# Last tile table built among the first tiles; three of four groups summed among the last tiles

### What does this kernel compute?

```python
probs = softmax(h_flat @ router_w)              # 2048 tokens, 128 wide
gates, idx = top_k(probs, 2)
gates = gates / gates.sum(-1, keepdims=True)
hid  = relu(einsum('nd,edf->nef', h_flat, exp_w1) + exp_b1)   # 8 experts, 512 wide
eout = einsum('nef,efd->ned', hid, exp_w2) + exp_b2
y    = einsum('ned,ne->nd', eout, combine)      # the two gated results of a token
return x + y
```

### What was edited?

The third table's steps move into the first two tiles of the loop, and the first transpositions and copies stand around the last group's ranks. Tiles that already hold nothing but finished groups (`early`) are numbered before those that became usable only with the last group (`late`), so that after 31 tiles every result of groups 0 to 2 has been made. Their `y` is loaded when these 31 tiles have been scattered; group 0 is added within tiles 36 and 37, groups 1 and 2 after the last tile, and ScalarE issues their stores. Group 3 is loaded, added and stored when all tiles are out. The filler matmuls behind the last ranks are gone. ScalarE waits for the region ends behind the first two tiles' activations.

```diff
@@ -50,6 +52,7 @@
 
 STAGES = [(G // 2, 0, full_after(G // 2 * N)), (G - 1, full_after(G // 2 * N), full_after((G - 1) * N)),
           (G, full_after((G - 1) * N), TILES)]
+EARLY = (2 * (G - 1) * N + E * (P - 1)) // P
 ROW = D + 2
 NW, NX, NY = 6, 12, 12
 LN_EPS, T_EPS, SOFTPLUS_EPS = 1e-5, 1e-8, 1e-8
@@ -200,6 +203,11 @@
         nth = [sb(f"nth{n}", [P, 1]) for n in range(len(STAGES))]
         taken = [sb(f"taken{n}", [P, 1]) for n in range(len(STAGES))]
         free = [sb(f"free{n}", [P, 1]) for n in range(len(STAGES))]
+        early = sb("early", [P, 1])
+        late = sb("late", [P, 1])
+        early_b = sb("early_b", [P, 1], BF16)
+        late_b = sb("late_b", [P, 1], BF16)
+        nth_late = sb("nth_late", [P, 1])
         pick = [sb(f"pick{n}", [P, t1 - t0]) for n, (_, t0, t1) in enumerate(STAGES)]
         table = sb("table", [1, TILES, 2], I32)
         blank = sb("blank", [P, ROW])
@@ -235,7 +243,7 @@
         def rank_ps(g):
             return bB[:, g * (TI + 1) * E:(g + 1) * (TI + 1) * E].rearrange("p (i e) -> p i e", e=E)
 
-        nth_ps = bB[:, 290:291]
+        nth_ps, nth_late_ps = bB[:, 290:291], bB[:, 291:292]
 
         def table_ps(n, which):
             _, t0, t1 = STAGES[n]
@@ -281,6 +289,12 @@
             if value > 0:
                 eng.wait_ge(s, value)
 
+        y_v = ys.rearrange("(g c p h k) d -> g p c (h k d)", g=G, c=GB, h=H, k=2)
+        out_v = out.rearrange("(g c) (p h) d -> g p c (h d)", g=G, h=H)
+
+        def x1_v(g):
+            return x1[:, g].rearrange("p (c h) d -> p c (h d)", h=H)
+
         block = ctx.enter_context(nc.Block())
 
         @block.sync
@@ -313,15 +327,18 @@
                 for j in range(t0, t1):
                     fetch(j)
 
+            def load_y(g):
+                sp.dma_start(y[:, g].rearrange("p c h k d -> p c (h k d)"), y_v[g]).then_inc(ld_y[g], 16)
+
+            for i in range(NY):
+                sp.wait_ge(sent[i], 16 * len(range(i, EARLY, NY)))
+            for g in range(G - 1):
+                load_y(g)
             for i in range(NY):
                 sp.wait_ge(sent[i], 16 * len(range(i, TILES, NY)))
-            y_v = ys.rearrange("(g c p h k) d -> g p c (h k d)", g=G, c=GB, h=H, k=2)
-            out_v = out.rearrange("(g c) (p h) d -> g p c (h d)", g=G, h=H)
-            for g in range(G):
-                sp.dma_start(y[:, g].rearrange("p c h k d -> p c (h k d)"), y_v[g]).then_inc(ld_y[g], 16)
-            for g in range(G):
-                sp.wait_ge(out_done, g + 1)
-                sp.dma_start(out_v[g], x1[:, g].rearrange("p (c h) d -> p c (h d)", h=H)).then_inc(stored, 16)
+            load_y(G - 1)
+            sp.wait_ge(out_done, G)
+            sp.dma_start(out_v[G - 1], x1_v(G - 1)).then_inc(stored, 16)
             sp.wait_ge(stored, 16 * G)
 
         @block.gpsimd
@@ -499,14 +516,18 @@
                     sc.activation(act_t[j % 2][:, f, :], zb[j % 2][:, f * P:(f + 1) * P], ACT.Relu,
                                   bias=b1[:, f:f + 1]).then_inc(act_a, 1)
 
-            act.wait_ge(tail_done, 1)
             relu(0)
             for j in range(TILES):
                 if j + 1 < TILES:
                     relu(j + 1)
+                if j == 0:
+                    act.wait_ge(tail_done, 1)
                 if j < E:
                     begin = act.value_load(tail[0:1, j:j + 1], min_val=j * REGION, max_val=j * REGION + TOK)
                     act.dma_start(rows.rearrange("q p c -> (q p) c")[bass.ds(begin, P)], blank[:, :]).then_inc(blanked, 16)
+            for g in range(G - 1):
+                act.wait_ge(out_done, g + 1)
+                act.dma_start(out_v[g], x1_v(g)).then_inc(stored, 16)
 
         @block.vector
         def _(dve):
@@ -660,12 +681,22 @@
                     link(v.tensor_scalar(used[n][:, :], held[n][:, :], limit, None, ALU.is_ge))
                 else:
                     link(v.tensor_scalar(used[n][:, :], held[n][:, :], limit, free[n - 1][:, 0:1], ALU.is_ge, ALU.mult))
-                v.tensor_copy(used_b[n][:, :], used[n][:, :]).then_inc(used_done, 1)
+                if g < G:
+                    v.tensor_copy(used_b[n][:, :], used[n][:, :]).then_inc(used_done, 1)
+                else:
+                    link(v.tensor_scalar(early[:, :], held[n - 1][:, :], limit, free[n - 1][:, 0:1], ALU.is_ge, ALU.mult))
+                    link(v.tensor_tensor(late[:, :], used[n][:, :], early[:, :], ALU.subtract))
+                    v.tensor_copy(early_b[:, :], early[:, :])
+                    v.tensor_copy(late_b[:, :], late[:, :]).then_inc(used_done, 1)
 
             def table_pick(n):
                 g, t0, t1 = STAGES[n]
                 dve.wait_ge(nth_done, n + 1)
-                link(v.tensor_copy(nth[n][:, :], nth_ps))
+                if g < G:
+                    link(v.tensor_copy(nth[n][:, :], nth_ps))
+                else:
+                    link(v.tensor_scalar(nth_late[:, :], nth_late_ps, late[:, 0:1], None, ALU.mult))
+                    link(v.scalar_tensor_tensor(nth[n][:, :], nth_ps, early[:, 0:1], nth_late[:, :], ALU.mult, ALU.add))
                 v.tensor_scalar(pick[n][:, :], iota_t[:, 0:t1 - t0], nth[n][:, 0:1], used[n][:, 0:1], ALU.is_equal, ALU.mult)\
                  .then_inc(pick_done, 1)
                 if g < G:
@@ -730,11 +761,6 @@
             style_affine(3)
             table_pick(1)
             table_out(1)
-            choose(3)
-            place(3)
-            table_used(2)
-            table_pick(2)
-            table_out(2)
 
             def take_hT(j):
                 dve.wait_ge(rowT_done, j + 1)
@@ -752,20 +778,35 @@
                 need(dve, sent[j % NY], 16 * (j // NY))
                 v.tensor_scalar(ysb[j % NY][:, :], yb2[j % 2][:, :], xrow[j % NX][:, D + 1:D + 2], None, ALU.mult).then_inc(ysb_done, 1)
 
+            def add_y(g, k):
+                mine = y[:, g, :, :, k, :].rearrange("p c h d -> p (c h) d")
+                if k == 0:
+                    dve.wait_ge(ld_y[g], 16)
+                    v.tensor_tensor(x1[:, g], x1[:, g], mine, ALU.add).then_inc(sum_done, 1)
+                else:
+                    dve.wait_ge(sum_done, g + 1)
+                    v.tensor_tensor(x1[:, g], x1[:, g], mine, ALU.add).then_inc(out_done, 1)
+
+            choose(3)
             take_hT(0)
+            place(3)
             take_hT(1)
+            table_used(2)
             for j in range(TILES):
                 if j + 2 < TILES:
                     take_hT(j + 2)
                 take_y(j)
                 gated(j)
-
-            for g in range(G):
-                dve.wait_ge(ld_y[g], 16)
-                yk = [y[:, g, :, :, k, :].rearrange("p c h d -> p (c h) d") for k in range(2)]
-                v.tensor_tensor(x1[:, g], x1[:, g], yk[0], ALU.add).then_inc(sum_done, 1)
-                dve.wait_ge(sum_done, g + 1)
-                v.tensor_tensor(x1[:, g], x1[:, g], yk[1], ALU.add).then_inc(out_done, 1)
+                if j == 0:
+                    table_pick(2)
+                if j == 1:
+                    table_out(2)
+                if j >= TILES - 3 and j < TILES - 1:
+                    add_y(0, j - (TILES - 3))
+
+            for g in range(1, G):
+                for k in range(2):
+                    add_y(g, k)
 
         @block.tensor
         def _(pe):
@@ -847,7 +888,12 @@
 
             def number(n):
                 pe.wait_ge(used_done, n + 1)
-                te.matmul(nth_ps, before_b[:, :], used_b[n][:, :], start=True, stop=True).then_inc(nth_done, 1)
+                if STAGES[n][0] < G:
+                    te.matmul(nth_ps, before_b[:, :], used_b[n][:, :], start=True, stop=True).then_inc(nth_done, 1)
+                else:
+                    te.matmul(nth_ps, before_b[:, :], early_b[:, :], start=True, stop=True)
+                    te.matmul(nth_late_ps, before_b[:, :], late_b[:, :], start=True, stop=False)
+                    te.matmul(nth_late_ps, ones_b[:, :], early_b[:, :], start=False, stop=True).then_inc(nth_done, 1)
 
             def look_up(n):
                 pe.wait_ge(pick_done, n + 1)
@@ -917,21 +963,19 @@
             look_up(1)
             keep_busy(1)
             logits(3)
-            keep_busy(4)
-            ranks(3)
-            keep_busy(4)
-            number(2)
-            keep_busy(2)
-            look_up(2)
 
             def turn(j):
                 pe.wait_ge(ld_row[j % NX], 16 * (j // NX + 1))
+                if j == 0:
+                    pe.wait_ge(rows_done, G)
                 need(pe, hT_done, j - 1)
                 te.transpose(tb[j % 2][:, 0:P], xrow[j % NX][:, 0:D], ident).then_inc(rowT_done, 1)
 
             def first(j):
                 pe.wait_ge(ld_w[j % NW], 16 * (j // NW + 1))
                 pe.wait_ge(hT_done, j + 1)
+                if j < 2:
+                    pe.wait_ge(centred, TI * (G - 1 + j))
                 need(pe, act_a, FC * (j - 1))
                 for f in range(FC):
```

(8 more changed lines are left out.)

### What did one profiled run look like?

The page is one execution under the profiler, slowest core; times in us unless marked ns, Lnnn a source line. Parts: engine busy times, 40 slices in busy tenths (PEclk is TensorE's granted clock), DMA queues, the critical chain, the costliest instruction groups (busy, mean ns, idle before and its releaser), DMA issues.

```text
span 160.0 us, 3682 instructions
## 1 busy us (share of the span) xinstructions
PE 131.6 (82%) x986; PEld 105.2 (66%) x991; DVE 85.2 (53%) x402; ACT 74.8 (47%) x234; POOL 77.8 (49%) x93
## 2 busy tenths in 40 slices
PE   6789989988887679799999999999999998990000
PEld 2247856444433534399899999999999997990000
DVE  2865899998766766424333333444443333431093
ACT  3048365545715733076365666665555565550000
POOL 8830000008777757777777555555444444444000
PEclk9999999999999995999999999999999999999655
DMA  4925800001111118988999988998888888000795
GB/s 118 307 81 160 369 2 0 0 0 33 54 54 51 66 40 243 300 222 210 319 255 271 301 237 227 254 248 245 242 241 237 229 238 246 30 16 0 210 389 187
DMA packets 18003, 27.72 MB, mean 173 GB/s; under 512 B 2985, under 2 KB 10286, under 8 KB 17856
## 3 DMA queue, kind: packets, MB, share of 16 engines
q1 hardware_dynamic: 14128, 19.84, 44.3%
q0 software_dynamic: 2272, 4.24, 7.6%
q10 hardware_dynamic: 1584, 3.42, 6.3%
HBM read 21.60 MB, written 6.33 MB: 175 GB/s over the span
## 4 chain that ended last, share of the span: by engine, by line
PE 49%; DVE 24%; DMA 15%; ACT 5%; issue 4%; SPq 1%; POOLq 0%; POOL 0%
PE zb L937 19%; PE yb L946 18%; DMA xrow<-rows 6%; DMA xT<-x_t 5%; DVE st L564 3%; PE tb L930 3%; DMA y<-ys 2%; DVE x L589 2%; ACT hn L417 2%; PE bA L824 2%; DVE xg L582 2%; DVE x L768 2%; DVE st_t L599 2%; ACT h L433 2%; DVE x L766 2%
## 5 line engine op out<-in xcount | busy, mean ns | idle before, releaser
L499 ACT ACTIVATE act<-zb,wst 128x128 f32<-128x128 f32 x156 | 44.4, 368 | 36.5 <-PE zb L937 35.7
L382 POOL DMA_INDIRECT ys<-ysb,xrow x39 | 38.4, 984 | 30.7 <-DVE ysb L753 28.3
L371 POOL DMA_INDIRECT rows<-packed_rows,slot x32 | 31.0, 970 | 35.2 <-issue 33.0
L937 PE MATMUL zb<-hT,wst 128*128 128x128 f32 x312 | 41.7, 277 | 0.9 <-DVE hT L742 0.4
L946 PE MATMUL yb<-w_sb,act 128*128 x312 | 41.1, 276 | 0.0
L937 PEld LDWEIGHTS zb<-hT,wst 128*128 128x128 f32 x312 | 37.9, 192 | 2.2 <-issue 2.2
L946 PEld LDWEIGHTS yb<-w_sb,act 128*128 128x128 f32 x312 | 37.9, 192 | 0.0
L747 DVE TENSOR_TENSOR yb<-yb,wst 128x128 f32<-128x128 f32 x39 | 11.4, 292 | 44.5 <-PE yb L946 44.5
L777 PE MATMUL tb<-warm_b 128*128 128x512 bf16 x100 | 27.6, 417 | 1.9 <-DVE warm_b L522 1.5
L777 PEld LDWEIGHTS tb<-warm_b 128*128 128x128 bf16 x105 | 10.4, 105 | 13.3 <-issue 3.8
L753 DVE TENSOR_SCALAR ysb<-yb,xrow 128x128 f32<-128x128 f32 x39 | 11.7, 300 | 1.4
(11 more groups left out here) (142 smaller groups left out, 125.9 us busy)
## 6 DMA issues: line engine op xcount, KB each, us to landing
wst<-wpack SPq DMA_DIRECT2D x39, 322.0 KB
xrow<-rows SPq DMA_DIRECT2D x39, 65.0 KB, 4.0
w_sb<-w ACTq DMA_DIRECT2D x1, 2048.0 KB, 7.6
y<-ys SPq DMA_DIRECT2D x4, 512.0 KB, 5.2
result<-x SPq DMA_DIRECT2D x4, 256.0 KB, 2.3
xT<-x_t SPq DMA_DIRECT2D x1, 768.0 KB, 8.1
ys<-ysb,xrow POOLq DMA_INDIRECT x39, 3.9
rows<-blank ACTq DMA_DIRECT2D x8, 65.0 KB
```

Source lines behind the costliest of these rows:

```text
L371: gp.indirect_dma_start(out=rows.rearrange("q p c -> (q p) c"), out_offset=bass.IndirectOffsetOnAxis(ap=slot[:, i, k:k + 1].bitcast(U32), ...
L382: gp.indirect_dma_start(out=ys[:, :], out_offset=bass.IndirectOffsetOnAxis(ap=xrow[j % NX][:, D:D + 1].bitcast(U32), axis=0), in_=ysb[j % ...
L499: sc.activation(act_t[j % 2][:, f, :], zb[j % 2][:, f * P:(f + 1) * P], ACT.Relu, bias=b1[:, f:f + 1]).then_inc(act_a, 1)
L937: mm = te.matmul(zb[j % 2][:, f * P:(f + 1) * P], wst[j % NW][:, f * P:(f + 1) * P], hT[j % 2][:, :], start=True, stop=True)
```

### What were the times without the change?

| | |
|---|---|
| median of three runs (lowest to highest) | 161.78 us (161.72 to 161.91) |
| the profiled execution's own time | 161.84 us |
| its span in the profile | 160.0 us |
| mean granted TensorE clock | 0.955 |
| busy: PE, DVE, ACT, POOL | 82%, 53%, 47%, 49% |
| chain that ended last, by engine | PE 49%, DVE 24%, DMA 15%, ACT 5% |
| fetch of a tile's rows, 65 KB, issue to landing, median | 4.0 us |
| store of a group's result, 256 KB, issue to landing, median | 2.3 us |

### What was predicted before the run?

Serial chains before and after the tile loop bound the kernel, with TensorE nearly always busy between if DMA can feed it; 161.8 - 4.0 (end) - 1.0 (front) gives 156.8 us, range 155.6 to 158.4.

### Faster or slower?

Faster: a run takes 1.8% less time than it did.

The change made the kernel faster, by less than was forecast. Over 26 executions of each the median went from 161.34 to 159.61 us (1.7 us less), the mean from 161.69 to 159.60 (2.1 less), the lowest from 159.73 to 156.75. The ratio is 0.9821, with a 95% interval of 0.9775 to 0.9867, which is 2.9 us (2.1 to 3.6); it counts only executions within 1.5% of the fastest of their kernel, 19 of the kernel before and 7 of the changed one, so it lies above what the medians and means of all executions show. That the kernel is faster is clear; whether it is by as much as 2% is not. The profiled execution took 159.57 us, its span 157.7.

What follows compares the result with a forecast made beforehand.

Steps and rivals of the forecast that it cites:

- the end: After the tile loop, the serial chain of scatter, load, adds and store: about 4.0 us saved.
- the front: Before the tile loop, first expert matmul starting sooner, less steps moved into the loop and late weights: 1.0 us net saved.
- the last load: After the loop, the last load of y has no companions and may be 0.3 us quicker.
- Six adds: After the loop, six of the eight adds move before or beside the last scatter and load: 4.1 us saved.
- the add ahead of the last bias: At the last tile, the second add of group 0 stands before its bias: about 0.4 us given back.
- The lead at the loop's start: At the loop's start, the first expert matmul may start at 65.1 instead of 66.94, 1.8 us sooner.
- The rows of tile 1: Before the first expert matmul, it needs only rows of tiles 0 and 1; the second is there at 64.9.
- The price of the lead: In the loop, the table's small matmuls and a short wait move in, costing some 0.6 us.
- late weights: At the loop's start, DMA is 0.95 busy, so part of the lead is lost; net 1.0 us counted.
- The way to the other side: Loop's first tiles: clock stays low without fillers, 5 us more, starved loop another 1, time 163; chance of slower 0.04.

### Why was the prediction right about the end and wrong about the front?

The prediction was 156.8 us, 4.0 saved at the end and 1.0 at the loop's start. The median came out at 159.61 us. The main cause of the gain is the end: with three of four groups loaded and summed before the last load lands, the last matmul stands 12.3 to 12.5 us before the end in the five profiles that have this part, against 15.9 to 16.1 in the three without it, and it is the whole gain. The other half of the change, building the last table among the first tiles, was to bring 1.0 us and cost 1.4 in the profile: the clock fell to half among the first tiles and TensorE waited for the table. The times agree with that, though four executions each can't prove it: with this half alone the kernel took 162.75 us beside 162.31 before, with the end's half alone 159.96 beside 160.14 for both together.

**The end, 4.0 forecast, 3.8 measured: right, in part by two errors that cancel.** Six adds went, 4.05 us, and the last load was 0.4 us quicker, as forecast. The 0.4 us that were to be lost to the add ahead of the last bias did not appear, because GpSimd's scatter issues, 1.28 us apart before and after, set the pace. But the last scatter took 0.6 longer (2.75 us in the profiles with this part, 2.12 in those without), a term that the prediction did not have; it runs beside adds and stores, and what makes it slower is not shown.

**The lead at the loop's start, 1.8 forecast, 1.4 to 2.1 measured: right.** The first expert matmul came 5.9 to 6.3 us behind the second table, in five profiles, instead of 7.7 to 8.0 in two of the kernel before. The rows of tile 1 set it, as was said, by a wait of 1.0 to 1.8 us where no fillers stood in it. In the kernel with the front alone, whose second table fell at the same 58.98 us, the matmul started at 65.02, where 65.1 had been forecast.

**The price of the lead was the step that failed.** The prediction put the table's steps in the loop as "The table's small matmuls and a short wait move into the loop, some 0.6", and kept the clock out of the sum. It took off another 0.2 us for late weights, which no run separates. From the first expert matmul to the fifth tile's transposition the kernel takes 4.98 us before and 8.36 after, 3.4 more, where 0.6 was counted. Variants of the changed kernel divide this:

- 1.6 us is the clock. With three filler matmuls (their result is not read) in the wait for tile 1's rows the stretch took 6.81 us, all of it at a granted clock of 1.00; without them it took 8.36 us, of which 3.4 at half the clock. In another execution of the changed kernel the low level held on longer, and the stretch took 9.20 us.
- 1.3 us is the table. With its steps moved to tiles 3 and 5 as well, the stretch took 5.49 us. Of the 1.3, up to 0.8 came back at the new places; the other 0.5 was waiting. In TensorE's program the table's look-up stands ahead of tile 1's second product, and it needs VectorE's pick, which comes after that engine's own work for tile 0: TensorE stood still 0.42 us for the pick, and the product followed the look-up.
- 0.5 us remains at the second and third tile wherever the table's steps stand; it is read as the first tiles' start-up and was not divided further.

So 3.4 lost against 2.0 gained: the front costs 1.4 us, and 3.8 less 1.4 leaves 2.4, between the 1.7 of the medians and the 2.9 of the ratio. That is one pair of profiles. From the second table to the fifth tile's transposition the kernels with this front took 14.3, 14.4 and 15.4 us, the kernel before 12.9 and 12.7, so the front cost 1.4 to 2.7. With the fillers and the later steps it was 11.8, and up to 0.8 came later: of the lead of about 2 us a few tenths were left.

**The way to the other side** that the prediction named was a clock that stays low once the fillers are gone. The size was too large: 1.6 us instead of five, since the level came back after 3.4 us (in one profile after 6.8, where the stretch took 0.8 us more). And the clock did not stay low, it was at 1.00 when the first tile began and fell behind the wait; in one profile it had not been low in front of the loop at all. It was named as the way to a slower kernel, with 4 chances in 100, and was left out of the sum; in all three profiles of this front without fillers it came, so it belonged into it. The Trainium skill, "TensorE: Matmul & The Clock Gate" (What's actually happening), says that the gate sets the clock by how busy the engine has been recently, at one of two levels. The profile of the changed kernel agrees at this place: busy 0.08 us from 66 to 67 and 0.59 from 68 to 69, then 0.50 of the full clock from 70 to 72. The profile with fillers and later table steps does not bear it out so simply: TensorE did nothing for 1.29 us from 65.9 to 67.2, and the clock stayed at 1.00. What makes it fall stays open.

**Chance between executions was taken too small.** The range, 155.6 to 158.4 us, left 1.6 us above the forecast, and the whole working came from one profile. The same kernel before took 159.7 to 168.6 us in 26 executions, and two profiles of it differ by 0.9 us in span with the same code. In the profile of the changed kernel a low stretch at 18 to 24 us put the second table at 61.30 instead of 58.98, in code that the change leaves alone, and its loop had almost no late rows; the two nearly cancel in its span.

**What stays open.** Why the clock fell behind the wait, and whether it was the fillers that held it, is not shown beyond the count: three profiles of three without fillers, none of two with them. Whether the changed order of fetches makes rows late more often can't be told: the part from tile 4 to the last matmul took 69.8 to 73.8 us in the six profiles of changed kernels and 71.3 and 72.0 in the two of before. Whether fillers and later table steps make the kernel faster is not shown by times either: with both, the ratio to the kernel before is 0.9733 (0.9605 to 0.986), for the change as it stands 0.9891 (0.9762 to 1.002), and the two overlap; the traces show the two prices going.

### What carries over to other kernels?

Work behind the last tile was worth here nearly what it took there, once an order of the tiles let most of it be ready early: six adds took 4.1 us, and 3.8 came out. A serial step that is moved into a loop is not free there, and must stand, in each engine's order, far enough behind its producer: a look-up one tile behind the pick made TensorE wait, two tiles behind it did not, and the steps still cost up to 0.8 us. And where an earlier start leaves TensorE waiting for its first rows, count the clock with the start: half-clock tiles ate 1.6 of the 2.0 us that were won. With three filler matmuls in the wait the clock stayed up in both profiles, without them it fell in all three; that is worth trying, and too few to be sure of.

### What did the runs show of the hardware?

A low stretch of the clock came where TensorE had been almost fully busy. The windows of the kernel after:

```profile
17.00:18.00 1.00, 1.00 (x9) 0.98 (x10) 1.00 (x6) 0.85 (x2) 0.00 (x0) 0.97 0.99 426
18.00:19.00 1.00, 1.00 (x6) 0.78 (x5) 0.97 (x7) 0.00 (x0) 0.00 (x0) 0.50 0.99 426
...
23.00:24.00 1.00, 1.00 (x5) 0.82 (x4) 1.00 (x4) 0.41 (x3) 0.00 (x0) 0.50 0.00 0
```

From 18.0 to 24.8 us the clock was at half, with busy shares of 1.00 from 17 on and 0.83 in the one microsecond before. The same code ran at the full clock there in both profiles of the kernel before and in three of changed kernels, though one of those had a shorter low stretch from 10.5 to 13.7. Where the stretch near 20 us stood, in three profiles (one of which had the shorter one too), the second table was written at 61.0 to 61.3 us; in the four profiles without any low stretch up to there, at 59.0 to 59.3; with the shorter one alone, at 60.4. The Trainium skill, "TensorE: Matmul & The Clock Gate" (What's actually happening), calls the cold start "run-variable"; why the clock fell in the middle of a busy stage is not shown by these runs. So with one core and unchanged code two executions can differ by 2 us in one stage, as much as this whole change is worth, and a difference between two single profiles has to be read stage by stage.
